# A two-layer graph network with experts: five stages of one kernel rearranged

### What is the reference?

```
x = x + attention over edges(norm(x), edges, edge_weight)        # 4 heads of 64
logits = norm(x) @ gate_w + gate_b; top 2 of 16 experts, probabilities normalised
x = x + sum over the 2 experts: p * ((silu(n @ w1) * (n @ w2)) @ w3)    # n = norm(x)
h = norm(x)
loop  = where(in_deg > 0, h @ loop_weight, h @ evolve_loop_weight)
score = h[src] . W_src + h[dst] . W_dst + rel_emb[etype] . W_rel, with W = W3 @ a
msg   = (h[src] + rel_emb[etype]) @ weight_neighbor * alpha      # alpha = e / e
x = x + relu(segment_sum(msg, dst)) + loop
x = x + norm(x) + w_sel * mlp(norm(x)) for the best half of the nodes
```

### What does the change do?

The W3 load (three pieces and a broadcast row) is issued in the first turn of the first edge loop, and its six row sums are made in three turns of that loop. The gating works on one chunk of five at a time, in five portions between which the logits of earlier tiles are added, and ScalarE normalises in place of VectorE. The mixing goes tile by tile, written out without a loop, ScalarE normalises, and the relation products are kept at the stage's end. The loop message becomes evolved + (loop - evolved) * [has edges], with X added by TensorE in the second edge loop; the degrees are summed by ScalarE tile by tile. A block's four record scatters are issued two in one step and two in the next.

```diff
-        def scatter(self, pool, k, ordered):
-            pool.wait_ge(self.kept, k + 1)
+        def scatter(self, pool, k, ordered, some=range(4)):
             n = COPIES[self.l]
-            if k >= n:
-                pool.wait_ge(self.scattered[k % n], 16 * KC * (k // n))
-            for j in range(KC):
+            if some[0] == 0:
+                pool.wait_ge(self.kept, k + 1)
+                if k >= n:
+                    pool.wait_ge(self.scattered[k % n], 16 * KC * (k // n))
+            for j in some:
...
             HOT_TURNS, RUN_TURNS = NB // 2, NBLK // 2 + 1
-            assert NB % 2 == 0 and DEPTH == 4 and HOT_TURNS + RUN_TURNS <= GROUPS[0] // DEPTH - 2
+            W3_TURNS = 3 * KD // 2
+            assert NB % 2 == 0 and DEPTH == 4 and HOT_TURNS + RUN_TURNS + W3_TURNS <= GROUPS[0] // DEPTH - 2
             bucket_marked, block_run = sem("l1_bucket_marked"), sem("l1_block_run")
+            w3r = sb("w3_rows", [P, 3 * KD, 3 * D], c=c)
+            arow = sb("a_row", [P, 3 * D], c=c)
+            w3_loaded = sem("l1_w3_loaded")
+            def l1_w3_load(q, r):
+                sp = nc.sync
+                if r == 0:
+                    sp.dma_start(arow[:, :], a["L1_gnn_a"].rearrange("n o -> (n o)").partition_broadcast(P))\
+                        .then_inc(w3_loaded, 16)
+                else:
+                    at = slice((r - 1) * KD, r * KD)
+                    sp.dma_start(w3r[:, at, :], a["L1_gnn_W3"].rearrange("(j p) n -> p j n", p=P)[:, at, :])\
+                        .then_inc(w3_loaded, 16)
+            def l1_w3_sums(q, r):
+                if r % 2 == 0:
+                    j = (q - (HOT_TURNS + RUN_TURNS)) * 2 + r // 2
+                    nc.vector.wait_ge(w3_loaded, 64)
+                    hold(nc.vector, "dve")
+                    row = w3r[:, bass.ds(j, 1), :].rearrange("p a n -> p (a n)")
+                    nc.vector.scalar_tensor_tensor(row, row, 1.0, arow[:, :], ALU.mult, ALU.mult,
+                                                   accum_out=wcol[:, bass.ds(j, 1)])
...
-                            dve_beside=l1_hot, dve_turns=HOT_TURNS, dve_beside2=l1_runs, dve_turns2=RUN_TURNS - 1,
-                            dve_after=l1_totals))
+                            dve_besides=((HOT_TURNS, l1_hot), (RUN_TURNS - 1, l1_runs), (W3_TURNS, l1_w3_sums)),
+                            sync_besides=((1, l1_w3_load),), dve_after=l1_totals))
...
-                    for h in range(H):
-                        f = acc0[:, :, h * O:(h + 1) * O]
-                        link(v.tensor_tensor(f, f, acc0[:, :, D + h:D + h + 1].to_broadcast([P, NT, O]), ALU.mult))
-                    link(v.tensor_tensor(X[:, :, :], X[:, :, :], acc0[:, :, 0:D], ALU.add))
                     dve.wait_ge(gloaded, 32)
-                    link(halves(0, NT))
-                    dn.moments(dve, link, 0, 0, NT)
-                    def logits(at):
-                        t, q, r = at
-                        v.tensor_tensor(prob[:, bass.ds(t, 1), :].rearrange("p a e -> p (a e)"),
-                                        dn.psF[:, r % 2, 0:NE], gb[:, :], ALU.add).then_inc(dn.used, 1)
-                    dn.run_dve(dve, logits)
+                    def prepare(i, j):
+                        t0 = i * CH
+                        at = slice(t0, t0 + CH)
+                        if j == 0:
+                            f = acc0[:, at, 0:D].rearrange("p t (h o) -> p t h o", h=H)
+                            link(v.tensor_tensor(f, f, acc0[:, at, D:D + H].unsqueeze(3).to_broadcast([P, CH, H, O]),
+                                                 ALU.mult))
+                        if j == 1:
+                            link(v.tensor_tensor(X[:, at, :], X[:, at, :], acc0[:, at, 0:D], ALU.add))
+                        if j == 2:
+                            link(halves(t0, 2))
+                        if j == 3:
+                            link(halves(t0 + 2, CH - 2))
+                        if j == 4:
+                            dn.variance(link, t0, CH)
+                    def finish(i):
+                        dn.inverse(dve, link, i, i * CH, CH)
+                        dn.shift(i * CH, CH).then_inc(moved, 1)
+                    for s in range(-LEAD, NT + 1):
+                        n = s + LEAD
+                        if n == CH:
+                            finish(0)
+                        if n < NT:
+                            prepare(n // CH, n % CH)
+                        if n % CH == 0 and CH < n <= NT:
+                            finish(n // CH - 1)
+                        if 1 <= s:
+                            r = (s - 1) % CH
+                            dve.wait_ge(dn.product, s)
+                            v.tensor_tensor(prob[:, s - 1, :], dn.psF[:, r % 2, 0:NE], gb[:, :], ALU.add)\
+                                .then_inc(dn.used, 1)
...
-                    dn.run_act(act)
+                    act.wait_ge(rel_t, 1)
+                    nc.scalar.activation(relT[:, :, :], psE[:, 2, 0:KD * R].rearrange("p (j r) -> p j r", j=KD), ACT.Copy)
+                    ready_table(act, ACT.Sqrt)
+                    for s in range(-3, NT):
+                        if (s + 3) % CH == 0 and s + 3 < NT:
+                            i = (s + 3) // CH
+                            dn.scalar_std(act, i, i * CH, CH)
+                        if 0 <= s + 2 < NT:
+                            act.wait_ge(moved, (s + 2) // CH + 1)
+                            dn.scaled(act, (s + 2, (s + 2) // CH, (s + 2) % CH))
+                        if s >= 0:
+                            dn.copy(act, (s, s // CH, s % CH))
+                    ready_table(act, ACT.Exp)
...
-                            if s - 1 in keep_at:
-                                es1.scatter(pool, keep_at[s - 1], ordered1)
+                            for late, some in enumerate(((0, 1), (2, 3))):
+                                if s - 1 - late in keep_at:
+                                    es1.scatter(pool, keep_at[s - 1 - late], ordered1, some)
...
-                            if s == 0:
-                                dve.wait_ge(w3_loaded, 32)
-                                link(v.tensor_tensor(w3r, w3r, arow.unsqueeze(1).to_broadcast([P, 3 * KD, 3 * D]),
-                                                     ALU.mult))
-                            if s == 1:
-                                link(v.tensor_reduce(wcol[:, :], w3r, AX.X, ALU.add))
...
-                        act.dma_start(arow, a["L1_gnn_a"].rearrange("n o -> (n o)").partition_broadcast(P))\
-                            .then_inc(w3_loaded, 16)
-                        act.dma_start(w3r, a["L1_gnn_W3"].rearrange("(j p) n -> p j n", p=P)).then_inc(w3_loaded, 16)
...
-                        def mix(i):
-                            dve.wait_ge(token_have, i + 1)
-                            for j in range(2):
-                                for k in range(CH):
-                                    t = bass.ds(i * CH + k, 1)
-                                    xt, row = (m.rearrange("p a d -> p (a d)")
-                                               for m in (X[:, t, :], token_rows[j][:, t, :]))
-                                    ins = v.scalar_tensor_tensor(xt, row, wts[:, j, t], xt, ALU.mult, ALU.add)
-                                ins.then_inc(mixed, 1)
-                                dve.wait_ge(mixed, i * 2 + (1 + j))
-                        def moments(i):
-                            mix(i)
-                            hold(dve, "dve")
-                            halves(i * CH, CH).then_inc(moment_steps, 1)
-                            steps = [1]
-                            dve.wait_ge(moment_steps, i * (dn.LINKS) + 1)
-                            def link(ins):
-                                steps[0] += 1
-                                ins.then_inc(moment_steps, 1)
-                                dve.wait_ge(moment_steps, i * dn.LINKS + steps[0])
-                            dn.moments(dve, link, i, i * CH, CH)
-                            assert steps[0] == dn.LINKS
+                        def keep_relations():
+                            dve.wait_ge(rel_p, 1)
+                            link(v.tensor_copy(relW[:, 0, :], psR[:, 0, 0:D]))
...
+                        def mix(t, j):
+                            xt, row = (m[:, t, :] for m in (X, token_rows[j]))
+                            v.scalar_tensor_tensor(xt, row, wts[:, j, t:t + 1], xt, ALU.mult, ALU.add).then_inc(mixed, 1)
+                        def finish(i):
+                            dn.inverse(dve, link, i, i * CH, CH)
+                            dn.shift(i * CH, CH).then_inc(moved, 1)
...
-                        def step(s, dyn):
-                            soon, last, prior = (dn.locate(s, dyn, d) for d in (2, -1, -2))
-                            if soon is not None:
-                                if soon[2] == 0:
-                                    moments(soon[1])
```

(149 more changed lines are left out.)

### What does the profiler show before the change?

One profiled execution on the slowest core, in us unless ns is written; L12 is line 12 of the kernel. 1 busy time (PEld: TensorE's weight loads), 2 busy tenths in 40 slices (PEclk: granted clock), 3 DMA queues, 4 the chain that ended last, 5 costly groups with the idle time before them and its releaser, 6 DMA issues. The chain is left out here.

```text
span 2459.1 us, 40427 instructions
## 1 busy us (share of the span) xinstructions
PE 1743.4 (71%) x9773; PEld 1303.2 (53%) x9773; DVE 1844.3 (75%) x4758; ACT 646.0 (26%) x1852; POOL 1411.4 (57%) x1204
## 2 busy tenths in 40 slices
PE   0799677777777744599989954466666666667997
PEld 0799445444444434588888853333333333345776
DVE  8998798888998867586666437677777777776395
ACT  0000100000000011111111113555555556524231
POOL 0588477777777700258888810577777777710200
PEclk9999876776677755799999987687788777678999
DMA  3011454444444520788989961577777777721001
GB/s 102 2 3 4 110 133 132 130 131 130 121 120 130 119 40 34 256 279 262 272 274 276 266 222 49 165 204 203 203 203 204 204 200 205 184 37 37 27 0 52
DMA packets 212749, 352.16 MB, mean 143 GB/s; under 512 B 49280, under 2 KB 122428, under 8 KB 212540
## 3 DMA queue, kind: packets, MB, share of 16 engines
q0 software_dynamic: 74656, 168.91, 27.5%
q1 hardware_dynamic: 137084, 179.46, 23.5%
q10 hardware_dynamic: 928, 2.75, 0.3%
HBM read 324.66 MB, written 26.36 MB: 143 GB/s over the span
## 5 line engine op out<-in xcount | busy, mean ns | idle before, releaser
L1071 POOL DMA_INDIRECT e_rows<-table,e_gidx x904 | 895.9, 991 | 276.8 <-issue 250.5
L1311 PE MATMUL e_psO<-e_rows,e_oh 128*128 128x260 f32 x880 | 359.4, 568 | 39.4 <-DVE acc L1136 34.8
L1136 DVE TENSOR_TENSOR acc<-acc,e_psO 128x260 f32 (+1 forms) x672 | 331.6, 493 | 37.8 <-PE e_psO L1311 6.5
L1311 PEld LDWEIGHTS e_psO<-e_rows,e_oh 128*128 128x128 f32 x880 | 220.2, 274 | 124.7 <-DVE acc L1136 74.2
L1212 PE MATMUL e_psA<-e_own_of_unit,e_ohT 128*128 (+2 forms) x904 | 107.6, 178 | 245.1 <-DVE e_ohT L1109 131.8
L2080 PE MATMUL e_psO<-e_rows,e_oh 128*128 128x456 bf16 x464 | 213.9, 461 | 90.8 <-DVE e_oh L2042 90.8
L1212 PEld LDWEIGHTS e_psA<-e_own_of_unit,e_ohT 128*128 128x128 bf16 x904 | 80.4, 99 | 355.5 <-issue 346.3
L714 POOL DMA_INDIRECT records<-ordered,s_chunk x68 | 150.9, 2218 | 100.7 <-DVE s_chunk L613 69.2
L688 PE MATMUL sort_ps<-work 125*109 125x64 f32 x850 | 159.7, 389 | 40.1 <-DVE work L678 34.4
L1635 POOL DMA_INDIRECT ln_xn<-token_rows,slot_row x64 | 108.4, 1694 | 126.5 <-POOLq L102 104.5
L688 PEld LDWEIGHTS sort_ps<-work 125*109 125x109 f32 x850 | 157.2, 304 | 43.2 <-DVE work L678 35.3
(11 more groups left out here) (384 smaller groups left out, 3619.9 us busy)
## 6 DMA issues: line engine op xcount, KB each, us to landing
hot_run<-in_L_ffn_w_dram SPq DMA_DIRECT2D x107, 512.0 KB, 5.8
XN<-in_L_ffn_w_dram SPq DMA_DIRECT2D x85, 512.0 KB, 4.9
e_edge_row<-edge_rows SPq DMA_DIRECT2D x116, 256.0 KB, 3.9
e_rows<-table,e_gidx POOLq DMA_INDIRECT x904, 3.0
e_edge_row<-edge_rows SPq DMA_DIRECT2D x110, 128.0 KB
table<-frow SPq DMA_DIRECT2D x25, 192.5 KB, 2.3
table<-frow SPq DMA_DIRECT2D x25, 130.0 KB, 2.0
token_rows<-ln_xn SPq DMA_DIRECT2D x25, 128.0 KB, 1.7
```

What stands on the lines that cost most here:

```text
L1071: pool.indirect_dma_start(out=rows[:, r, t, 0:width], out_offset=None, in_=table, in_offset=bass.IndirectOffsetOnAxis(ap=gidx[:, r, t:t + ...
L1136: v.tensor_tensor(d, d, psO[:, units * (r % (4 // units)) + j, 0:accw], ALU.add).then_inc(S["added"], 1)
L1311: return pe.matmul(out[:, 0:A0], oh[:, r, t, :], rows[:, r, t, :], start=start, stop=stop)
```

### How long did it take before?

| | us |
|---|---|
| median of 3 runs | 2458.95 |
| profiled execution, its own time | 2460.78 |
| its span in the trace | 2459.1 |
| TensorE matmul busy | 1743.4 (71%) |
| VectorE busy | 1844.3 (75%) |
| ScalarE busy | 646.0 (26%) |
| GpSimd busy | 1411.4 (57%) |
| mean granted TensorE clock | 0.812 |
| gating: first VectorE instruction to last logits | 883.14 to 942.62 |
| experts: first and last product of the gated halves (VectorE) | 1011.98 to 1436.02 |
| mixing and features: first to last VectorE instruction | 1451.05 to 1553.27 |
| update: first VectorE instruction | 2180.72 |

### What happened to the run time?

The kernel now needs 1.6% less time.

The changed kernel takes 2416.11 us, the median of 8 runs (2412.75 to 2426.36); the kernel before, on the same chip, 2458.16 us (2451.59 to 2463.23). The ratio is 0.9838, with a 95% interval of 0.9819 to 0.9858: 42 us less. The profiled execution took 2416.3 us.

What follows compares the result with a forecast made beforehand. The prediction took each stage to be bounded by its own chain. Savings of 11 (gating), 22 (mixing), 11 (update), 6 (W3 load) and 8 (split), less 4 costs, made 54 us: 2405 us, between 2380 and 2432.

Steps and rivals of the forecast that it cites:

- Slices in the gating: Gating: about 37 us of VectorE work, logits included, overlaps the tiles; 59.5 us becomes 48 us, saving 11.
- Mixing by tile: Mixing: done tile by tile, the stage falls from 102 us to near 80 us, a saving of 22 us.
- The move of the norm to ScalarE: Mixing: ScalarE takes the norm, 0.41 us per tile on VectorE, and needs about 2.3 us a tile.
- The 6 us of relation products: Mixing: 6 us of these stood ahead of the old stage, counted in its 102 us.
- The update was to save 11 us: Update: 5.36 us degree reduction and 25 additions (0.35 us each after overlap) go, some 3 us start returns.
- The W3 load was to leave 6 us less to wait: Experts' start: the first product's 25.55 us wait shrinks by up to 9 us at 270 GB/s, counted as 6.
- The 4 us that the prediction set aside as costs: Edge loops: W3 sums and load in the first, an extra TensorE product per turn in the second, 4 us together.
- A further product per turn in the second edge loop: Second edge loop: an extra TensorE product per turn, part of 4 us costs counted together with W3 work.
- The way in which the change could have lost: Mixing, update, edge loops: ScalarE bounds the first two; some 230 groups lengthen 0.3 us each, 70 us; 2475 us; slower 0.03.
- Splitting the record scatters: Experts: TensorE waits 29.4 us for gathered rows behind four scatters in a row; splitting returns only part, 8 us.

### Why the prediction came out right, and which term was wrong

The prediction was 2405 us with 2380 to 2432 us, a gain of 54 us; measured were 2416.11 us and a gain of 42 us. **The main cause of the gain is that VectorE holds up three dense stages less: gating gave 11.3 us and the mixing 15 to 20 us, where its work now stands between the tiles, and the update 11.2 us, where it has less work. The experts' start, where the W3 load stood, gave 9 us more. The split of the record scatters took 7 to 9 us back.** Of these, the norm's part in the mixing and the split were tested by kernels of their own; the shares of gating, update and W3 load are read from the stages' times, each of which holds several edits at once.

A part of the hit is luck. Without the split the forecast was a gain of 46 us. With the split taken out, the changed kernel gained 57 us over the kernel before on its chip; 42 us and the 9 us that the split alone cost in the kernel before make 51 us. So the other terms were together 5 to 11 us low, and that hid a third to two thirds of the error in a term that had the wrong sign and was some 16 us off. Point by point:

- *Slices in the gating were to save 11 us, since VectorE's work then overlaps the tiles.* Right: 59.5 us before and in a second kernel with the old gating, 48.1 us in six profiles with the new one. The first logits come 16 us into the stage and not 30. What the norm on ScalarE and the code without a loop gave of it was not tested.

- *Mixing by tile was to save 22 us.* Right in kind, a little high: 101.5 and 100.5 us with the old stage, 81.7 to 85.8 us in six profiles with the new. The timeline of VectorE in the kernel before shows what was wrong with the old stage:
```profile
1490.12 2.07 DVE L1854 SCALAR_TENSOR_TENSOR X<-acc,wts,X  x5
1492.43 2.07 DVE L1854 SCALAR_TENSOR_TENSOR X<-loops,wts,X  x5 [0.25 <-DVE X L1854]
1494.75 1.73 DVE L191 BATCH_NORM_STATS2 sixes<-X  x5 [0.25 <-DVE X L1854]
...
1499.03 0.19 DVE L234 RECIPROCAL norm_of<-norm_of  x1 [0.78 <-ACT norm_of L251]
```
From 1490.12 to 1499.22 VectorE serves no tile that TensorE or ScalarE could go on with, some 9 us in each of the five chunks. The new order puts this work between the tiles; it is also written out without a loop, and no run separates the two. The move of the norm to ScalarE, which the prediction counted along, gave nothing that shows: with the norm back on VectorE, in the new order, the stage took 82.45 us. The prediction counted 2.3 us of ScalarE a tile. ScalarE does not bound the new stage alone: five tiles take 13.4 us, with VectorE busy 10.6 and ScalarE 9.6 of them; they wait for each other in turns. The 6 us of relation products ahead of the old stage also hid some of the landing of the token rows: without them VectorE waits 3.50 us at the same place.

- *The update was to save 11 us.* Right: 53.9 to 42.8 us. A tile takes 1.4 us of VectorE in place of 1.8, the reduction of 5.36 us over the degrees is gone, some 5 us of waits come back once.

- *The W3 load was to leave 6 us less to wait at the experts' start, at most 9 us by the bandwidth.* Low: the first gated product waits 25.6 us before and 26.0 us in a second kernel that has the load there, 15.3 to 16.8 us in six without it, 9 to 10 us less. No run put the load back alone. In its new place in the first edge loop the work costs nothing that can be told from chance: the time up to the gating was 880.1 to 886.6 us in six profiles that have it there (883.2 us in the mean), 883.1 and 881.7 us in two that have not. The 3.4 us by which the first edge loop ends later in the profile of the changed kernel are within that spread. The 4 us that the prediction set aside as costs do not show.

- *A further product per turn in the second edge loop was to cost little.* Right: 622.1 us against 622.5 us. The way in which the change could have lost, edge loops longer by 0.3 us a group and 70 us in all, is not seen.

- *Splitting the record scatters was to return 8 us, since four in a row delay the gathers of token rows; the DMA engines being nearly full, it was not to be more.* **This step was wrong in sign and in its reason.** With the split alone added to the kernel before, the experts (first to last gated product) grew from 423.4 to 431.3 us, and the kernel took 1.0037 (1.0022 to 1.0051) of its time, 9 us more. With the split alone taken from the changed kernel, the experts fell from 427.5 to 420.8 us and the kernel took 2404.2 us, 0.9766 of the time of the kernel before on the same chip, against 0.9838 for the whole change.

What stood behind it: the prediction took TensorE's wait of 29.4 us for gathered rows for a matter of order. It is the wait for a full queue. GpSimd issues every gather, result scatter and record scatter. Between the eleventh and the 59th gated product, the middle stretch, it is busy 275 us in the kernel before, and with its 157 gaps of 0.30 us that makes 322 of 326 us (columns: stretch and length, busy us of PE, PEld, DVE, ACT and POOL, granted clock, DMA share, GB/s):
```profile
1079.50:1405.60 326.10, 298.53 (x2417) 281.57 (x2417) 215.31 (x234) 63.71 (x144) 275.29 (x157) 0.98 0.89 270
```
Cutting the loads of the expert weights from 512 to 32 KB left the stage at 423.0 us, against 427.5, with a DMA share of 0.26; leaving out the record scatters, under 1 MB, took it to 391.7 us. So GpSimd, and not the DMA engines, was the bound. The split takes no work out of that queue, and here it made the work longer.

And a part of what fills the queue is VectorE. In each sorting block three of its instructions (L666, L671 and L675 in the changed kernel), called the marks here, build the one-hot matrices that place the edges. Timeline of both engines in the changed kernel:
```profile
1163.36 2.99 DVE L666 TENSOR_TENSOR acc<-s_pos,iota 125x2725 bf16<-125x2725 int32 x1
1163.84 4.29 POOL L1688 DMA_INDIRECT ln_xn<-token_rows,slot_row  x1 [0.30 <-issue]
1166.26 0.99 DVE L671 TENSOR_TENSOR acc<-s_pos,iota 125x800 bf16<-125x800 int32 x1
1167.29 3.50 DVE L675 TENSOR_TENSOR acc<-acc 125x3200 bf16<-125x3200 bf16 x1
1168.43 3.22 POOL L1697 DMA_INDIRECT chosen_rows<-ln_xT,slot_row  x1 [0.30 <-issue]
...
1171.96 0.97 POOL L1688 DMA_INDIRECT ln_xn<-token_rows,slot_row  x1 [0.30 <-issue]
```
A gather that takes 0.97 us alone takes 4.29 us when it meets the two instructions L666 and L671, and ends 0.88 us after them (1168.13 against 1167.25); the next one ends 0.86 us after L675 (1171.65 against 1170.79). In each of the seven profiles that have the marks, 32 of the GpSimd instructions of the middle stretch took over 2.5 us, and all 32 lay across marks. With the marks left out none was slow, GpSimd's work fell from 283 to 198 us, and the experts took 385.2 us, with TensorE busy 289 of 291 us in the stretch. VectorE's saved time is not the reason: with the record scatters left out and the marks kept the stage took 391.7 us. TensorE's wait for gathered rows in the stage was 35.2 us in the changed kernel, 26.1 us in it without the split, 31.1 us in the kernel before with the split alone, and gone both without the marks and without the record scatters.

Why the split makes it worse by 7 to 8 us is only partly seen. GpSimd's work in the stretch is 273 and 275 us without it, 281 to 284 us in four kernels with it, at the same number of instructions. Taken against the quick ones of their kind, those held up by the marks lose 82 and 85 us without the split and 86 to 88 us with it. Those lengthened by 0.1 us or more beside shorter VectorE instructions of the sort are 8 and 10 without it, with some 4 us, and 15 to 19 with it, with some 8 to 9 us. The split brings more of them into VectorE's way. Which instruction meets which was not controlled in any run, so this last link is read from overlaps and not shown by an experiment.

### What carries over to other kernels?

Where chunks of serial work on one engine stand ahead of a tile pipeline, put that work between the tiles; the two stages rebuilt so gave 11 and 15 to 20 us here, and in the mixing it made no difference which engine does the norm. Before reordering an engine's queue for someone who waits on it, add up its busy time and its gaps over the stretch. At 322 of 326 us fewer or shorter instructions are what helps; another order removes none, and here it lengthened them by some 8 us in 275. When single instructions of GpSimd take three to four times their usual time, look first at what VectorE runs at that moment. Test a bundle of changes part by part: this one would have been about 9 us faster without one of its five parts.

### What did the runs show of the hardware?

- VectorE's TENSOR_TENSOR with both inputs in SBUF held up the indirect DMAs that GpSimd issues. A gather or result scatter of 0.97 to 1.0 us alone took mostly 3.2 to 4.8 us, until 0.84 to 0.89 us after the end of the VectorE instruction; a record scatter, 1.5 us alone, until 1.35 to 1.44 us after it. The Trainium skill, in "SBUF — State Buffer", section "Who interferes with whom", describes an exclusive lock on the ports that the two engines share, and says that a VectorE instruction with two SBUF inputs contends with a GpSimd instruction that reads SBUF. The trace agrees with that form of it, if issuing an indirect DMA counts as such a read, which no run here shows. The same section says that tensor_tensor was seen not to stall DMA, and infers that it leaves free the port that descriptors are written through; here, for these three instructions and indirect DMAs, the measurement decides otherwise.
- The holding up went one way. The three VectorE instructions took 2.99, 0.98 to 0.99 and 3.49 to 3.50 us in all seven profiles that have them. A GpSimd instruction that had begun before the first of the three, even 0.05 us before, kept its quick time and did not delay it (9 to 14 such cases in the middle stretch of six profiles); all that began during the three were held up.
- Shorter TENSOR_TENSORs (0.8 us, 125x650) did little: gathers and result scatters beside them took 0.96 to 1.66 us.
- The DMA engines moved 266 GB/s at a share of 0.87 in the changed kernel and 304 GB/s at 0.98 when GpSimd no longer lagged: a share near nine tenths was no sign that they were the bound.
